# A pipelined attention and expert layer: norm applications on ScalarE, one mask matmul, the output bias by a matmul, and work moved between steps

## What was changed

- The score bank is started by one 308-column matmul of the mask against ones with 128 rows of contraction (all but the first of the mask rows are zero), ahead of the waits on q and k. Before, four 77-column matmuls with one row of contraction ended it.
- The row of the output bias is added into bY by one 512-column matmul (sel, cxr) that starts the accumulator. Two GpSimd additions of that row to xres are gone. The row is held as two f16 parts, in rows 0 and 32 of cxr.
- Both layer norms are applied on ScalarE as scale times input plus bias. VectorE computes the bias, minus mean times reciprocal deviation (nb, nb2). Before, VectorE applied them.
- The second norm's statistics move from step 4 to 5 and its application from 5 to 6; the transposes of its result move from step 6 to 7 and from bank bP1 to bP0; the one-hot part of the routing moves from step 2 to 3; one of the first norm's statistics moves from step 7 to 6.
- On GpSimd two rotations by half-size operations become one operation, for q and for k; the powers of the first norm become one operation and move from the end of step 7 to step 0; the weight splits move to steps 3, 6 and 6 (from 2, 4 and 6), and ScalarE's halves of them to 2, 4 and 5 (from 1, 3 and 5); the four list records of a batch go out one by one in steps 7, 0, 1 and 2, not all in step 7.

```diff
-        cx = sb("cx", [P, D], f32)
+        cxr, sel = sb("cxr", [P, D], f16), sb("sel", [P, P], f16)
...
-        maskr = sb("maskr", [1, B, SK], bf16)
+        maskr = sb("maskr", [P, B, SK], bf16)
...
+        cx, cxh = xn2[:, 0, :], xn2[:, 1, 0:D // 2].bitcast(f16)
...
+        HI_AT, LO_AT, RECORDS_AT = (2, 4, 5), (3, 6, 6), {7: (0,), 0: (1,), 1: (2,), 2: (3,)}
...
-        P0 = {"Q3": 0, "Tx": 1, "Q0": 1, "Q1": 1, "Q2": 1}
-        P1 = {"G": -2, "V1": 0, "Tc": 1, "K0": 1, "R": -2, "V0": 1, "X2": -1, "K1": 1}
-        LOOP0, LOOP1 = 2, B - 2
+        P0 = {"Q3": 0, "Tx": 1, "Q0": 1, "Q1": 1, "Q2": 1, "X2": -1}
+        P1 = {"G": -2, "V1": 0, "Tc": 1, "K0": 1, "R": -2, "V0": 1, "K1": 1}
+        LOOP0, LOOP1 = 3, B - 2
...
+                mrow = maskr[:, b, :] if isinstance(b, int) else maskr[:, bass.ds(b, 1), :].squeeze(1)
+                nc.tensor.matmul(dst, ones[:, :], mrow.unsqueeze(1).broadcast_to([P, HG, SK]), start=True, stop=False,
+                                 skip_group_check=True)
                 if t == 0:
                     wait(pe, "q_ready", b * G + g + 1)
                     wait(pe, "k_placed", (b * 2 + g // 2 + 1) * HG * 16)
                 cols = slice(t * P, (t + 1) * P)
-                mrow = maskr[0:1, b, :] if isinstance(b, int) else maskr[0:1, bass.ds(b, 1), :].squeeze(1)
                 for a in range(2):
                     last = mm3(pe, dst, qh[:, g, a, cols], ql[:, g, a, cols], kh[:, g // 2, g % 2, a, :], kl[:, g // 2, g % 2, a, :],
-                               a == 0, False, check=False)
-                for h in range(HG):
-                    last = nc.tensor.matmul(dst[:, h * SK:(h + 1) * SK], ones[0:1, :], mrow, start=False, stop=True,
-                                            skip_group_check=True)
+                               False, a == 1, check=False)
                 last.then_inc(s["scores_done"], 1)
 
             bb, jj = lag(b, j, 1)
...
+            if j == 7 and has(b - 1):
+                wait(pe, "p0_free", turn(P0, "X2", b, -1))
+                wait(pe, "xn2_done", b * T)
+                for t in range(T):
+                    for k in range(KC):
+                        last = nc.tensor.transpose(bP0[:, (t * KC + k) * P:(t * KC + k + 1) * P], xn2[:, t, k * P:(k + 1) * P], ident)
+                last.then_inc(s["p0_full"], 1)
...
                 if jj == 0:
                     wait(pe, "x1_done", bb)
+                    if isinstance(bb, int) and bb == 0:
+                        wait(pe, "cx_ready", 5)
+                    nc.tensor.matmul(bY[:, :], sel[:, :], cxr[:, :].unsqueeze(1).broadcast_to([P, T, D]), start=True, stop=False,
+                                     skip_group_check=True)
                 for c in range(2):
                     last = mm3(pe, bY[:, t * D:(t + 1) * D], oTh[:, jj % 2, c, :], oTl[:, jj % 2, c, :],
-                               woh[:, 2 * g + c, :], wol[:, 2 * g + c, :], jj == 0 and c == 0,
+                               woh[:, 2 * g + c, :], wol[:, 2 * g + c, :], False,
                                jj >= U - 2 and c == 1, check=False)
                 last.then_inc(s["wo_done"], 1)
...
+                wait(pe, "p0_free", turn(P0, "X2", b - 1, -1) + 1)
...
-            if j == 6 and has(b - 1):
-                wait(pe, "p1_free", turn(P1, "X2", b, -1))
-                wait(pe, "xn2_done", b * T)
-                for t in range(T):
-                    for k in range(KC):
-                        last = nc.tensor.transpose(bP1[:, (t * KC + k) * P:(t * KC + k + 1) * P], xn2[:, t, k * P:(k + 1) * P], ident)
-                last.then_inc(s["p1_full"], 1)
-
...
+            if j == 6 and has(b - 1):
+
+                wait(act, "ln2_shift", b)
+                wait(act, "xn_out", (b - 1) * 16)
+                if has(b - 2):
+                    wait(act, "p0_full", turn(P0, "X2", b - 1, -1) + 1)
+                for t in range(T):
+                    nc.scalar.activation(xn2[:, t, :], xres[:, t, :], ACT.Identity, bias=nb2[:, t:t + 1],
+                                         scale=rstd2[:, t:t + 1]).then_inc(s["xn2_done"], 1)
+            if j == 7 and has(b - 1):
+                wait(act, "p0_full", turn(P0, "X2", b, -1) + 1)
+                nc.scalar.activation(x2T[:, :, :, :].rearrange("p t k q -> p (t k q)"), bP0[:, :], ACT.Copy).then_inc(s["p0_free"], 1)
+            if j in HI_AT and has(b):
+
+                i = HI_AT.index(j)
                 wait(act, "w_in", b * 48 + 48)
                 nc.scalar.activation(expert(i, b, 0), stage[:, i, :], ACT.Copy).then_inc(s["wsplit_hi"], 1)
             if j == 3 and has(b - 2):
-                wait(act, "route1", (b - 1) * NR1)
+                wait(act, "route1", (b - 2) * NR1 + 3)
                 nc.scalar.activation(ed[:, :], dlt[:, :], ACT.Exp).then_inc(s["edelta"], 1)
...
+            if j == 0 and has(b + 1):
+
+                wait(act, "ln1_shift", b + 2)
+                for t in range(T):
+                    nc.scalar.activation(xin[:, t, :], xin[:, t, :], ACT.Identity, bias=nb[:, t:t + 1], scale=rstd[:, t:t + 1]).then_inc(s["xn_done"], 1)
+                nc.scalar.activation(cin[0:SK, :], cin[0:SK, :], ACT.Identity, bias=nb[0:SK, 2:3], scale=rstd[0:SK, 2:3]).then_inc(s["xn_done"], 1)
...
+            if j == 6 and has(b - 1):
+                c = b - 1
+                wait(dve, "ln2_pow", b)
+                wait(dve, "xn2_done", c * T)
+                V.scalar_tensor_tensor(nb2[:, :], mv2[:, :, 0], -1.0, rstd2[:, :], ALU.mult, ALU.mult).then_inc(s["ln2_shift"], 1)
...
-                wait(dve, "ln1_pow", (b + 2) * 2)
-                for t in range(T):
-                    V.tensor_scalar(xin[:, t, :], xin[:, t, :], mv[:, t, 0:1], rstd[:, t:t + 1], ALU.subtract, ALU.mult).then_inc(s["xn_done"], 1)
-                V.tensor_scalar(cin[0:SK, :], cin[0:SK, :], mv[0:SK, 2, 0:1], rstd[0:SK, 2:3], ALU.subtract, ALU.mult).then_inc(s["xn_done"], 1)
+                wait(dve, "ln1_pow", b + 2)
+                wait(dve, "xn_done", (b + 1) * 3)
...
+            if j == 3 and has(b - 2):
+                route_onehot(dve, b)
...
-                wait(dve, "xc_done", b * T)
+                wait(dve, "xres_in", b * 16)
...
-            if j == 4 and has(b - 1):
+            if j == 5 and has(b - 1):
...
-            if j == 5 and has(b - 1):
-                c = b - 1
-                wait(dve, "ln2_pow", b)
-                wait(dve, "xn_out", c * 16)
-                if has(b - 2):
-                    wait(dve, "p1_full", turn(P1, "X2", b, -2) + 1)
-                for t in range(T):
-                    V.tensor_scalar(xn2[:, t, :], xres[:, t, :], mv2[:, t, 0:1], rstd2[:, t:t + 1], ALU.subtract, ALU.mult).then_inc(s["xn2_done"], 1)
...
-            if j == 7 and has(b + 2):
-
-
+            if j == 6 and has(b + 2):
                 c = b + 2
                 wait(dve, "x_in", (c + 1) * 32)
+                V.bn_stats(st[0:SK, 2, :], cin[0:SK, :]).then_inc(s["ln1"], 1)
+            if j == 7 and has(b + 2):
+
+
+                c = b + 2
                 for t in range(T):
                     V.bn_stats(st[:, t, :], xin[:, t, :]).then_inc(s["ln1"], 1)
-                V.bn_stats(st[0:SK, 2, :], cin[0:SK, :]).then_inc(s["ln1"], 1)
...
-            V.tensor_scalar(cx[:, :], cx[:, :], tgx[:, 0:1], None, ALU.mult).then_inc(s["cx_ready"], 1)
+            V.tensor_copy(cxh[:, :], cx[:, :]).then_inc(s["cx_ready"], 1)
+            dve.wait_ge(s["cx_ready"], 2)
+            V.tensor_tensor(cx[:, :], cx[:, :], cxh[:, :], ALU.subtract).then_inc(s["cx_ready"], 1)
+            dve.wait_ge(s["zeroed"], 12)
+            V.tensor_copy(cxr[0:1, :], cxh[0:1, :]).then_inc(s["cx_ready"], 1)
+            dve.wait_ge(s["cx_ready"], 3)
+            V.tensor_scalar(cxr[32:33, :], cx[32:33, :], 2048.0, None, ALU.mult).then_inc(s["cx_ready"], 1)
...
+        sines = cst[:, C_SINN:C_SINN + 2 * S].rearrange("p (a s) -> p a s", a=2)
...
+            if j == 0 and has(b + 1):
+                c = b + 1
+                wait(pool, "ln1", (c + 1) * NLN1)
+                Q.tensor_tensor(rstd[:, :], vv[:, :], mhalf[:, :], ALU.pow).then_inc(s["ln1_pow"], 1)
+            if j == 6 and has(b - 1):
+                wait(pool, "ln2", b * NLN2)
...
-                for a, col in ((0, C_SINN), (1, C_SIN)):
-                    Q.tensor_tensor(kt2[:, :, a, :], ks[:, :, 1 - a, :], cst[:, col:col + SK].unsqueeze(1).broadcast_to([P, 2, SK]),
-                                    ALU.mult).then_inc(s["kt2_done"], 1)
+                Q.tensor_tensor(kt2[:, :, :, :], ks[:, :, ::-1, :], sines[:, :, 0:SK].unsqueeze(1).broadcast_to([P, 2, 2, SK]),
+                                ALU.mult).then_inc(s["kt2_done"], 1)
...
-                for a, col in ((0, C_SINN), (1, C_SIN)):
-                    Q.tensor_tensor(qt2[:, a, :], qs[:, 1 - a, :], cst[:, col:col + S], ALU.mult).then_inc(s["qt2_done"], 1)
-            if j == 2 and has(b - 1):
-
-                wait(pool, "xres_in", b * 16)
```

(79 more changed lines are left out.)

12 lines of the change are left out of this document (5 added, 7 removed).

## The program it belongs to

```python
x = x + jnp.tanh(g_xattn[0]) * xattn(_layernorm(x), ctx, ctx, lens)
x = x + jnp.tanh(g_ffn[0]) * ffn(_layernorm(x))
# xattn(q_in, ctx, ctx, lens):
q, k, v = (_layer_norm(s, ln_g, ln_b) @ W + b for s, W, b in ...)   # q from x; k, v from ctx
q, k = _rope(q), _rope(k)
scores = jnp.einsum('bhqd,bhkd->bhqk', q, k) * (1.0 / np.sqrt(64))
attn = jax.nn.softmax(jnp.where(valid, scores, -jnp.inf), axis=-1)
out = jnp.einsum('bhqk,bhkd->bhqd', attn, v) @ Wo + bo
# ffn(x):
top_w, top_i = jax.lax.top_k(x @ gate_kernel, 2)        # weights: softmax of top_w
y = sum over the two experts n of  w_n * ((silu(x @ w0[n]) * (x @ w1[n])) @ wo[n])
```

## The kernel as it stood

| | before |
|---|---|
| device time, median of 3 (us) | 995.47 (990.75 to 998.76) |
| time of the profiled execution (us) | 997.12 |
| its span (us) | 995.3 |
| TensorE matmul busy (us) | 897.0 (90%) |
| TensorE weight load busy (us) | 663.4 (67%) |
| VectorE busy (us) | 700.2 (70%) |
| GpSimd busy (us) | 651.4 (65%) |
| ScalarE busy (us) | 553.2 (56%) |

### One profiled run, no edit

How to read it: one execution, slowest core, us unless ns; L and a number is a source line. 1 busy time by engine, 2 the same in 40 slices (tenths; PEclk the granted TensorE clock), 3 DMA queues, 4 the chain that set the end, 5 groups by cost and what they waited for, 6 DMA issues and landing times. The chain is left out here.

```text
span 995.3 us, 27704 instructions
## 1 busy us (share of the span) xinstructions
PE 897.0 (90%) x8371; PEld 663.4 (67%) x8407; DVE 700.2 (70%) x1802; ACT 553.2 (56%) x1575; POOL 651.4 (65%) x731
## 2 busy tenths in 40 slices
PE   6999999999999999999999999619999999999991
PEld 6678877777777777777777777505555666556661
DVE  6668899999999999999999997624433444334430
ACT  3467766766666666667667666304444444444440
POOL 2756757867767767767768766443676666667652
PEclk9899999999999999999999999859999999999995
DMA  6212222221222212212212212115879777987782
GB/s 223 64 26 77 62 61 61 59 63 58 59 58 63 59 48 72 59 41 80 59 35 85 59 22 75 44 32 97 113 132 115 131 127 123 116 125 127 123 117 33
DMA packets 169463, 79.23 MB, mean 80 GB/s; under 512 B 129674, under 2 KB 162146, under 8 KB 169410
## 3 DMA queue, kind: packets, MB, share of 16 engines
q1 hardware_dynamic: 153730, 59.87, 26.4%
q0 software_dynamic: 15680, 18.69, 13.1%
HBM read 36.57 MB, written 18.29 MB: 55 GB/s over the span
## 5 line engine op out<-in xcount | busy, mean ns | idle before, releaser
L628 ACT ACTIVATE e<-bank,nmx 128x77 f32<-128x77 f32 x512 | 124.1, 329 | 145.4 <-DVE nmx L768 145.4
L1137 POOL DMA_INDIRECT out_dram<-wql,pair x71 | 114.1, 1607 | 68.9 <-issue 46.4
L1080 POOL TENSOR_TENSOR qt<-qs,cst 128x256 f32<-128x256 f32 x128 | 97.1, 778 | 56.7 <-DVE tok L926 30.9
L1092 POOL TENSOR_TENSOR ql<-qp,qh 128x512 bf16<-128x512 f32 x64 | 81.8, 1279 | 67.2 <-ACT qh L653 66.9
L442 PE MATMUL bank<-cst,e 128*77 128x128 f32 x512 | 84.7, 288 | 16.4 <-ACT e L628 16.4
L1125 POOL DMA_INDIRECT wkh<-xn_rows,pair x71 | 72.9, 1027 | 38.4 <-issue 20.1
L774 DVE TENSOR_TENSOR pTl<-bank,pTh 77x512 bf16<-77x512 f32 x128 | 86.8, 678 | 15.3 <-ACT pTh L620 15.2
L620 ACT ACTIVATE pTh<-bank 77x512 f16<-77x512 f32 x128 | 77.0, 602 | 36.1 <-PE bank L442 35.9
L388 PE MATMUL bank<-kbd,qh 128*128 128x308 f16 x256 | 76.1, 297 | 4.5 <-DMA kbd<-kst 3.2
L1117 POOL DMA_INDIRECT pair_list<-rec,adr x64 | 64.5, 1009 | 23.5 <-issue 15.3
L390 PE MATMUL bank<-kbd,ql 128*128 128x308 f16 x256 | 75.6, 295 | 0.0
(11 more groups left out here) (215 smaller groups left out, 3071.2 us busy)
## 6 DMA issues: line engine op xcount, KB each, us to landing
stage<-in_L_ffn_w_kernel_dram SPq DMA_DIRECT2D x32, 256.0 KB, 3.3
kbd<-kst SPq DMA_DIRECT2D x128, 38.5 KB, 2.2
xin<-in_x_dram SPq DMA_DIRECT2D x16, 256.0 KB
stage<-in_L_ffn_wo_kernel_dram SPq DMA_DIRECT2D x16, 256.0 KB, 4.3
xres<-in_x_dram SPq DMA_DIRECT2D x16, 256.0 KB
out_dram<-xres SPq DMA_DIRECT2D x16, 256.0 KB, 2.2
xn_rows<-xn SPq DMA_DIRECT2D x16, 256.0 KB
cin<-in_ctx_dram SPq DMA_DIRECT2D x16, 77.0 KB
```

Of the source, the lines that this page charges most:

```text
L628: last = nc.scalar.activation(e[:, j % 2, cols], bS[j % 2][:, cols], ACT.Exp, bias=nmx[:, j % 2, h:h + 1])
L1080: Q.tensor_tensor(qt2[:, a, :], qs[:, 1 - a, :], cst[:, col:col + S], ALU.mult).then_inc(s["qt2_done"], 1)
L1092: Q.tensor_tensor(ql[:, g, :, :], qp[:, :, :], qh[:, g, :, :], ALU.subtract).then_inc(s["q_ready"], 1)
L1137: Q.indirect_dma_start(out, bass.IndirectOffsetOnAxis(pair[:, kk, 0:1], 0), yw[:, kk % 4, :], None, compute_op=ALU.add).then_inc(s[f"scatt ...
```

## A guess before measuring

VectorE and TensorE were taken to share the attention stage's limit; 2.0 us per batch (TensorE's 1.4 plus part of its idle) over 15 batches gave 30 us, with perhaps 1 us lost at start and drain: 966 us, range 944 to 986.

## Measured

Run time went down by 3.5%.

| | before | after |
|---|---|---|
| device time, median (us) | 995.98 (990.75 to 998.76, 4 runs) | 961.59 (956.66 to 963.81, 4 runs) |
| time of the profiled execution (us) | 997.12 | 960.36 |
| its span (us) | 995.3 | 958.4 |
| TensorE matmul busy (us) | 897.0 | 868.1 |
| VectorE busy (us) | 700.2 | 659.0 |

The ratio after to before is 0.9654, 95% interval 0.9598 to 0.9710. Where the 36.9 us of the span came from is read from the instruction that VectorE executes first in every attention step, the maximum over the scores (nmx). Its first execution starts at 43.36 us before and at 43.01 after; its 128th at 629.06 and 596.16. So 32.6 us of the gain lie between them: 4.1 in the first four batches (145.0 to 140.9 us), 28.0 in the other eleven (412.9 to 384.9) and 0.4 in the last steps. From the 128th to the first expert matmul it is 39.7 us before (668.78) and 38.5 after (634.70).

What follows compares the result with a forecast made beforehand.

Steps and rivals of the forecast that it cites:

- Step 6: Attention stage total: 2.0 us per batch over 15 batches, 30 us; start and drain cost perhaps 1 us more.
- Step 1: Attention stage: VectorE and TensorE share the limit, busy 282.0 and 285.5 of 303.2 us, each about 2 idle per batch.
- Step 2: VectorE in attention: norm applications leave, 2.8 us per batch; two bias operations return, 0.4; it gains 2.4.
- Step 3: ScalarE in attention: the norm applications land there, 2.1 us per batch, fitting into 12 idle.
- Step 4: TensorE score products: one mask matmul saves 0.2 us eight times per batch; bias matmul costs 0.2; gain 1.4.
- Step 5: Attention loop: moving one-hot, statistics and x2 transposes to lighter steps recovers some VectorE and TensorE idle; no separate size.
- The rival: Attention: longer chain ahead of the transposes stalls TensorE over 2 us per batch, about 1005 us; chance of slower 0.05.

## Review

### Why the prediction was right

The measured 961.59 us lies 4.4 from the predicted 966, inside the range of 944 to 986. The size was right, in part by luck (step 6); the reason given for it was only half of it.

The main cause: taking work off VectorE and TensorE pays only when the rest of the work is moved to other steps at the same time. In each step of the attention loop the engines hand work to each other in a fixed order, so what an engine is spared in one step it can lose again waiting in that step or the next. With the norms on ScalarE and the single mask matmul, but every piece in its old step, the kernel took 995.90 us (ratio to before 0.9991, 0.9974 to 1.0007). With the whole rest of the change, but the norms on VectorE and the mask in four matmuls, 1013.32 us (1.0181, 1.0152 to 1.0210). With everything, 961.59 (0.9654, 0.9598 to 0.9710).

The traces show two things that the moves change. The long steps lose work to the short ones: before, step 4 lasted 6.61 us and step 6 lasted 3.28; after, 4.14 and 4.49. And VectorE's operations take less time, since fewer of them lie beside a GpSimd operation that holds them up: between the kernel with both parts in the old steps and the changed one, VectorE's busy time per batch fell from 33.8 to 31.7 us for the same operations, and the period from 37.90 to 35.02. So up to 2.2 of these 2.9 us may be shorter operations. How much of the gain each of the two makes isn't shown: no run changes one without the other.

**Step 1, VectorE and TensorE share the limit.** Not right as it was stated: relieving one of them, or both, in the old steps did not shorten the period. It was 37.72 us before, 37.75 with the single mask matmul alone, which frees TensorE, 37.90 with the norms off VectorE, and 37.90 with both. TensorE came near its limit only when VectorE was relieved and the work moved: with the whole change but the old mask, TensorE was busy for 293.08 of 300 us and the kernel took 980.63 us, 19 more than with the new one. The busy shares of 93% and 94% before didn't tell this apart. The Trainium skill says in "Perfetto Trace Analysis", section "Identifying the Most-Contended Engine", that for TensorE the matmul busy share is not a good measure of how close it is to its roofline. The kernel before fits that: at a busy share of 94% TensorE could be relieved without any effect on the period.

**Step 2, VectorE gains 2.4 us per batch.** The direction was right and the size too small for the full change: 3.6 us (35.2 to 31.7 busy). The applications gave the 2.8 that were counted. The two operations that compute the biases cost (6.1 + 2.5) / 6 = 1.4 and not 0.4: the one for the second norm takes 1,024 ns on average, against about 150 for such an operation undisturbed. A net 2.2 us came from operations whose work is unchanged: qp, the sum of the two rotation products of q, fell from 951 to 721 ns four times per batch, the variance operation of the first norm (vv) from 1,276 to 234 ns, and two routing operations (oh and dlt) on 32 and 2 elements from 675 and 617 to 193 and 161, while another (Mh) rose from 175 to 1,052. So the prediction's guess that less overlap with GpSimd may ease VectorE was right, and it belonged into the sum. The two additions that it named for it are little of it: with them back on GpSimd VectorE was busy for 32.1 us per batch, not 31.7, and the kernel took 961.35 us. With the norms moved and nothing else, VectorE gained only 1.4 us (35.2 to 33.8), as qp and qt (VectorE's product in the rotation of q) took longer.

**Step 3, the norms fit into ScalarE's 12 idle us per batch.** By the sum they did: ScalarE's busy time rose by 2.6 us per batch, where the prediction had 2.1. By the step they didn't. Moved alone, in the old steps, they took nothing off the period (37.90 us), and the kernel was slower: 1005.16 us, ratio 1.0112 (1.0085 to 1.0139). Of the 8.2 us that its profile is longer the eleven batches of the steady loop make 1.9; 4.6 arise in the fourth batch alone, and 3.0 in the expert tiles, whose code is the same. What causes those stays open. With the mask matmul beside them the kernel took 995.90 us at the same period. An average of 12 idle us hides that ScalarE has no gap in the second part of step 5: its 1.09 us of the second norm stand ahead of an f16 copy for which VectorE then waits 1.34 us. The Trainium skill says in "Perfetto Trace Analysis", section "Optimizing Scalar/DVE Operations", that it may make sense to offload work from a saturated VectorE to ScalarE. The full change agrees with that: the kernel took 1003.98 us when only the norms went back. The run with the norms alone doesn't: VectorE was busy for 93% of the time, and the offload didn't pay.

**Step 4, the mask matmul saves 0.2 us, eight times per batch.** Right in size: the end of a score product to the transposes fell by 0.33 us and one slot of 0.13 came at the start. With it alone TensorE's busy time fell by 1.4 us per batch; in the full change by 2.1, where the prediction had 1.4 with the bias matmul. It shortens the loop only in the changed kernel, where it is worth 19 us. Alone it left the period as it was; the kernel took 990.74 us (0.9955, 0.9932 to 0.9977), and of the 6.0 us that its profile is shorter 3.5 lie behind the last maximum over the scores.

**Step 5, the moves between steps recover some of the idle time of both engines.** This was mis-sized most: the prediction had it as an addition to the reliefs, within the idle 2 us, while it is what makes them count. The moves on VectorE, ScalarE and TensorE (second norm one step later, one-hot from step 2 to 3, statistics from 7 to 6) are the larger part. Without them, and with all else except the bias matmul, the kernel took 1014.15 us at a period of 39.47; without GpSimd's new schedule, and with them, 978.53 us. GpSimd's schedule needs them: added to the kernel with mask and norms in the old steps it cost 1.6 us per batch, and VectorE's busy time rose by 1.5, as more of its operations lay beside GpSimd's. Which single one of these moves matters most wasn't tried.

**Step 6, 2.0 us per batch over 15 batches, and 1 us of start and drain.** The sum of 30 us came near the 32.6 that were won up to the last attention step because two errors offset each other, and that is luck. Per batch of the steady loop the gain was larger, 28.0 / 11 = 2.5 us, since VectorE's relief was counted too small and the gain was bounded by TensorE's 1.4. But it wasn't won 15 times: the first four batches gave 4.1 us together. Of the end of the stage 1.2 us were won, not lost. Another 2.8 us of the span lie in the expert tiles, which the prediction had as untouched and whose code is.

**The rival, that the longer chain to the norm stalls TensorE.** It was to cost over 2 us per batch and give about 1005 us. It didn't happen in the full change: over six batches TensorE waited 2.5 us ahead of the second norm's transposes (L474), 0.4 per batch, and 5.7 us for the placed keys (L391).

```profile
PE bank L391 <- DMA kbd<-kst: 5.7, 6, 1.9
PE bank L474 <- ACT qs L709: 2.5, 6, 0.6
```

Its mechanism is real in another mixture: with the norms back on VectorE TensorE waited 16.0 us in 300 for the second norm, 2 us per batch, and the kernel took 1003.98 us.

### What to carry to other kernels

In a loop whose engines hand over in fixed steps, compare the lengths of the steps before the busy shares: take the distance between the starts of one instruction that recurs in each, and work through the longest step. An engine's idle time per batch is room for more work only in the steps in which it is idle. Compare also how long the same operation takes before and after: here VectorE's busy time differed by 2.2 us per batch between two kernels in which it executes the same operations. A relief that gives nothing alone need not be thrown away: here two reliefs and a rearrangement gave ratios of 0.9991 and 1.0181 apart and 0.9654 together, so bundles should be tested from both ends, by adding a part alone and by taking it away from the whole.

### What the runs showed of the hardware

Many VectorE operations that start beside a running GpSimd operation on SBUF are held until that has ended. Before, qp, which reads two operands from SBUF, started at 322.99 us beside a GpSimd subtraction that ran from 322.96 to 324.12, and took 1.69 us; without a neighbour it takes 0.68. The difference of 1.01 is nearly all of the neighbour's rest. After, the pair has changed, but not the effect:

```profile
303.58 1.05 DVE L923 TENSOR_TENSOR Mh<-oh 128x16 f16<-128x16 f32 x1
```

```profile
303.44 1.15 POOL L1133 TENSOR_TENSOR ql<-qp,qh 128x512 bf16<-128x512 f32 x1 [1.34 <-ACT qh L671]
```

An operation on 16 elements per partition, 0.18 us in the kernel before, lasts until GpSimd's has ended. Operations with a single input can be held too: with GpSimd's new schedule in the old steps, a cast of 4 elements per partition (rec from tok) started at 302.84 and took 1.24 us, until 304.08, beside a GpSimd rotation from 302.77 to 304.05; elsewhere it takes 0.16. In the kernel before, vv, a tensor_scalar on 2 elements, took 1.28 us from 338.03 on, beside a GpSimd subtraction from 338.10 to 339.27; after, it takes 0.23. VectorE's operations that read PSUM aren't held: in the changed kernel nmx took its usual 0.46 us at 300.92 and pTl 0.69 at 301.67, beside a GpSimd operation from 300.84 to 302.10.

The Trainium skill describes this in "SBUF — State Buffer", section "Who interferes with whom": the two engines share a pair of ports as an exclusive lock; a VectorE operation with two SBUF inputs contends with GpSimd's reads, and one with at most one SBUF input doesn't, unless it runs in a mode that uses both port pairs, which cast and tensor_scalar can enter. The rows agree with it for two inputs and for PSUM; that the held cast and tensor_scalar ran in such a mode, no trace shows. Where a small operation of VectorE lands beside a long one of GpSimd therefore decides whether it costs 0.2 or 1 us, and moving either engine's work by a step changes the other's durations.
